# Attention and mixture-of-experts kernel: query-normalisation steps put ahead of softmax-denominator steps, and null-row copies moved behind the second exponential

## What was changed

Three parts. In windows 0 to 2 the tables are joined so that at a place with both kinds of step the query steps come first: `sq` and `y` before `hi_o` at (2, end) on ACT; on DVE `red` before `lo_o`, `norm` or `rr` at the places "end", and at (7, pre) `qn` 2 before `ev` 2, at (9, pre) `qn` 3 before `norm` 2. In windows 1 to 3 the null rows' second half is copied (`eh` 1) and split (`el` 1) behind the second exponential of the first iteration. For the next batch's x, the first transposes (`T` 0) move from iteration 2 to iteration 1 of the last window, with `xh` 0 and `xl` 0, and the first half's `xy` 0 and `xr` 0 move one place or one window ahead, so that the `xn` steps start earlier.

```diff
-PE_X = {(1, "mid"): (("TQo", 0),), (2, "mid"): (("TQo", 1), ("T", 0)), (3, "mid"): (("T", 1),), (3, "end"): (("T", 2),),
+PE_X = {(1, "pre"): (("T", 0),), (1, "mid"): (("TQo", 0),), (2, "mid"): (("TQo", 1),), (3, "mid"): (("T", 1),), (3, "end"): (("T", 2),),
...
-ACT_N = {(0, "mid"): (("eh", 0), ("eh", 1))}
+ACT_N = {(0, "mid"): (("eh", 0),), (0, "end"): (("eh", 1),)}
...
-ACT_E = {(9, "end"): (("xy", 0),)}
-ACT_X = {(2, "end"): (("xh", 0),), (3, "end"): (("xh", 1), ("xh", 2)), (4, "end"): (("xh", 3), ("xy", 1)), (5, "end"): (("xh", 4),),
+ACT_E = {(8, "end"): (("xy", 0),)}
+ACT_X = {(1, "end"): (("xh", 0),), (3, "end"): (("xh", 1), ("xh", 2)), (4, "end"): (("xh", 3), ("xy", 1)), (5, "end"): (("xh", 4),),
...
-DVE_N = {(0, "mid"): (("el", 0), ("el", 1))}
+DVE_N = {(0, "mid"): (("el", 0),), (0, "end"): (("el", 1),)}
...
-DVE_E = {(3, "mid"): (("xs", 0),), (4, "mid"): (("xs", 1),), (6, "mid"): (("xs", 2),), (7, "mid"): (("xs", 3),), (8, "mid"): (("xv", 0),)}
-DVE_X = {(0, "pre"): (("xr", 0),), (1, "pre"): (("xn", 0), ("xn", 1)), (1, "end"): (("xn", 2), ("xn", 3)),
-         (2, "end"): (("xl", 0), ("xs", 4)), (3, "pre"): (("xs", 5),), (3, "end"): (("xl", 1),), (4, "pre"): (("xs", 6), ("xs", 7)),
+DVE_E = {(3, "mid"): (("xs", 0),), (4, "mid"): (("xs", 1),), (6, "mid"): (("xs", 2),), (7, "mid"): (("xs", 3),), (8, "mid"): (("xv", 0),), (9, "mid"): (("xr", 0),)}
+DVE_X = {(0, "pre"): (("xn", 0),), (1, "pre"): (("xn", 1),), (1, "end"): (("xl", 0), ("xn", 2)),
+         (2, "end"): (("xn", 3), ("xs", 4)), (3, "pre"): (("xs", 5),), (3, "end"): (("xl", 1),), (4, "pre"): (("xs", 6), ("xs", 7)),
...
# ScalarE's windows
-                    table = together((ACT_TAIL if b else {}) if d == 0 else ACT_N, ACT_D)
+                    head = (ACT_TAIL if b else {}) if d == 0 else ACT_N
+                    table = together(head, ACT_Q, ACT_D) if d < 3 else together(head, ACT_D)
                     if d < 3:
-                        table = together(table, ACT_Q)
...
# VectorE's windows
-                    table = together((DVE_TAIL if b else {}) if d == 0 else DVE_N, DVE_D)
+                    head = (DVE_TAIL if b else {}) if d == 0 else DVE_N
+                    table = together(head, DVE_Q, DVE_D) if d < 3 else together(head, DVE_D)
                     if d < 3:
-                        table = together(table, DVE_Q)
```

## What the kernel has to compute

```python
q = (xn @ Wq).reshape(b, n, 16, 64).transpose(0, 2, 1, 3)
kv = xn @ Wkv                         # one k and v for all heads
q = l2norm(q) * q_scale
k = l2norm(k) * k_scale               # k, v with the null row in front
sim = einsum('bhid,bjd->bhij', q, k) * 8.0 + attn_bias
sim = where(causal, neg, sim)
attn = softmax(sim, axis=-1)
out = einsum('bhij,bjd->bhid', attn, v)
x = x + ln(out.reshape(b, n, 1024) @ Wout, g_out)
x = x + moe(x)
```

## Where the time went without the edit

| | |
|---|---|
| median of 3 runs | 2374.98 us (2374.36 to 2375.36) |
| profiled execution | 2375.28 us, its span 2373.5 us |
| PE busy | 2149.7 us (91%) |
| DVE busy | 1352.8 us (57%) |
| ACT busy | 905.0 us (38%) |
| set-up ahead of the first scores | about 0 to 193 us of the span |
| attention | about 193 to 1480 us |
| routing and experts | the rest |

### Its profile

How to read it: one execution, slowest core, us unless ns; L and a number is a source line. 1 busy time by engine, 2 the same in 40 slices (tenths; PEclk the granted TensorE clock), 3 DMA queues, 4 the chain that set the end, 5 groups by cost and what they waited for, 6 DMA issues and landing times. The chain is left out here.

```text
span 2373.5 us, 30882 instructions
## 1 busy us (share of the span) xinstructions
PE 2149.7 (91%) x10478; PEld 1473.4 (62%) x10479; DVE 1352.8 (57%) x2685; ACT 905.0 (38%) x1478; POOL 173.7 (7%) x205
## 2 busy tenths in 40 slices
PE   3457999999999999999999999994999999999998
PEld 2256666677666677666677666573885444444786
DVE  4735667776667776667776666666342222222466
ACT  2213555534554534554534554521112222222211
POOL 0300000000000000000000000004440000000244
PEclk9757999999999999999999999996999999999999
DMA  5124111124110124110124110025873222222576
GB/s 128 59 67 151 54 36 37 54 72 151 54 51 21 54 72 151 54 54 19 54 72 152 53 36 19 18 71 179 290 263 100 88 88 88 94 92 88 165 230 199
DMA packets 139071, 224.14 MB, mean 94 GB/s; under 512 B 19136, under 2 KB 68928, under 8 KB 136912
## 3 DMA queue, kind: packets, MB, share of 16 engines
q1 hardware_dynamic: 122256, 185.65, 24.1%
q0 software_dynamic: 10240, 33.56, 4.4%
q10 hardware_dynamic: 6464, 3.46, 0.6%
HBM read 142.87 MB, written 79.77 MB: 94 GB/s over the span
## 5 line engine op out<-in xcount | busy, mean ns | idle before, releaser
L876 PE MATMUL psV<-E,V 128*128 128x512 f32 (+3 forms) x1536 | 567.8, 504 | 0.0
L1094 DVE TENSOR_TENSOR E<-E,EB 128x1024 f32<-128x1024 f32 (+3 forms) x384 | 355.0, 955 | 161.6 <-ACT E L660 159.6
L660 ACT ACTIVATE E<-psS,negc 128x1024 f32<-128x1024 f32 (+1 forms) x320 | 323.8, 1023 | 237.3 <-PE psS L853 235.5
L876 PEld LDWEIGHTS psV<-E,V 128*128 128x128 f32 x1536 | 270.2, 194 | 185.2 <-issue 135.9
L853 PE MATMUL psS<-QT,KT 64*128 64x512 f32 (+3 forms) x2304 | 261.3, 362 | 6.1 <-ACT E L660 6.1
L1740 PE MATMUL m_G<-m_wgu,m_late 128*128 x576 | 259.1, 592 | 0.0
L1864 DVE TENSOR_TENSOR m_lh<-m_G,m_lh 128x256 f32<-128x256 f32 (+1 forms) x104 | 52.7, 507 | 358.3 <-ACT m_lh L1659 358.3
L853 PEld LDWEIGHTS psS<-QT,KT 64*128 64x128 f32 x2304 | 187.8, 189 | 72.6 <-issue 35.8
L899 PE MATMUL psQ<-Wst,xnTh 128*128 128x256 f32 x896 | 198.5, 320 | 37.0 <-DVE qn L1132 37.0
L1659 ACT ACTIVATE m_lh<-m_G 128x256 f32<-128x256 f32 (+1 forms) x104 | 46.8, 450 | 394.0 <-PE m_G L1740 216.5
L899 PEld LDWEIGHTS psQ<-Wst,xnTh 128*128 128x128 f32 x896 | 152.5, 206 | 66.4 <-DVE qn L1132 42.0
(11 more groups left out here) (310 smaller groups left out, 3436.0 us busy)
## 6 DMA issues: line engine op xcount, KB each, us to landing
EB<-bias_rows SPq DMA_DIRECT2D x32, 1024.0 KB, 5.8
sorted_rows<-zero SPq DMA_DIRECT2D x4, 4608.0 KB, 22.6
m_xq<-sorted_rows SPq DMA_DIRECT2D x72, 256.0 KB, 2.7
expert_rows<-m_yo SPq DMA_DIRECT2D x72, 256.0 KB, 2.0
Wst<-wq_parts SPq DMA_DIRECT2D x16, 1024.0 KB, 7.8
xtok<-in_x SPq DMA_DIRECT2D x8, 1024.0 KB, 8.7
xt<-in_x SPq DMA_DIRECT2D x32, 256.0 KB, 2.8
x_rows<-y SPq DMA_DIRECT2D x32, 256.0 KB, 2.0
```

Of the source, the lines that this page charges most:

```text
L660: act.activation(E[:, F % 4, :, 0:w], psS[F % 2][:, :, 0:w], ACT.Exp, bias=sb["negc"][:]).then_inc(e["exp_made"], 1)
L876: ins = pe.matmul(psV[:, h, q - 512 * c:q - 512 * c + w], V3[:, j, DH * (1 - h):DH * (3 - h)], E[:, F % 4, h, at:at + w], start=False, sto ...
L1094: ins = dve.tensor_tensor(E[:, F % 4, :, at:at + w], E[:, F % 4, :, at:at + w], EB[n % 2][:, :, q - P * j:q - P * j + w], ALU.mult)
```

## Measured

New time over old: 0.9752, so faster.

| | before | after |
|---|---|---|
| median of the runs | 2374.67 us (2367.44 to 2375.36, 4 runs) | 2313.73 us (2309.07 to 2320.57, 4 runs) |
| span of the profiled execution | 2373.5 us | 2307.3 us |
| granted clock over the span | 0.949 | 0.964 |

The ratio is 0.9752 (95% interval 0.9719 to 0.9786): the kernel became 61 us faster by the medians (51 to 67 us by the ratio's interval), where 34 us were forecast (2341 us, range 2334 to 2350). The direction and the place were right; the size was nearly twice as large.

A forecast was written before the change was run, and what follows sets the result against it. The prediction took TensorE to set the attention's pace, busy 345.7 of 367 us in one batch, so its idle time counts. Removing twelve waits gains 12 x (3.0 - 0.15), about 34 us: 2375 - 34 = 2341 us, range 2334 to 2350.

The forecast's parts named there:

- The direction and the place: Attention: faster by over 0.2%, chance 0.95; TensorE's largest idle piece is the query projection waiting for query scaling, 37.0 us.
- The idle time: Twelve query-preparing windows: scaling moved first fits VectorE's 2.54 us idle, gaining 12 x (3.0 - 0.15), about 34 us.
- TensorE's wait for the copy: Attention: the null-row product's wait for the numerator copy, 8.8 us before, may grow by the 2 us subtracted.
- The failed step: Whole kernel: only the idle-time gain is subtracted, 2375 - 34 = 2341 us.
- The way to the other side: Attention's 1,284 us: clock granted 0.93 instead of 0.96 adds about 38 us, about 2379 us; slower by over 0.2%, chance 0.02.
- The small parts: Last windows: null-row copies and earlier transposes move work between places where TensorE loses little; 2 us either way.

## Review

### Why the prediction was right in place and too small in size

**The main cause, as the runs show it.** On VectorE, in each of the twelve windows that prepare queries, the scaling of query step 2 stood behind a copy that could not start before TensorE finished its values. TensorE then waited 3.0 us for the scaling. With only this pair exchanged the kernel took 2310.69 us, 0.976 of the time before (0.9737 to 0.9783); the whole change took 2313.73 us, 0.9752 (0.9719 to 0.9786). With the whole change and only this pair turned back it took 2367.25 us, 0.9997 (0.9985 to 1.0009). So the pair is both enough and needed. It gains twice: TensorE's pauses go, and with them most of the stretches of lower clock behind them.

**The idle time: right for the pair.** It was forecast that the scaling fits into the 2.54 us in which VectorE idled, that the projection then follows at once and the copy runs beside it, and that a pause loses 3.0 - 0.15 us. With the pair alone exchanged, TensorE's idle time over two middle batches fell from 31.6 to 14.1 us, 2.9 us for each of the six pauses there; twelve make 35 us. TensorE's wait for the copy, forecast to grow by 2 us, grew from 8.8 to 11.7 us. In the trace after the whole change, the wait for the scaling is 0.8 us in all, and the next values start 0.1 us behind the end of the copy. With the whole change the idle time fell by less, 12.5 us over the two batches, as its other parts brought small waits of their own.

**The failed step: no term for the clock.** The sum took matmuls to last as long as before, 2375 - 34 = 2341 us. But TensorE's clock had been dropping to 1.2 GHz behind pauses: in the 6 us behind each of the twelve, the granted clock was 0.50 to 0.72 in eleven cases and 1.00 in one. Behind the pause that ended at 332.38 us it was 0.56 from 333 to 336 us, and a pair of 256-column matmuls took 0.63 us instead of 0.40. Over the two middle batches the clock was 0.97 before and 1.00 after the change, and the same matmuls were busy 678.4 us before and 657.9 after, 20.5 us less. The clock, which is given to 0.01, accounts for that: 0.03 x 710 = 21 us. That is more than the idle time saved there, 12.5 us.

**The size of that term by itself.** Twenty-four matmuls that nobody reads, put into each of the twelve pauses, left the pauses as long as they were (2.98 us from the start of the copy to the projection in both kernels) and made the kernel 24.6 us faster, 2345.64 us against 2370.22 (ratio 0.9905, 0.988 to 0.993, which is 17 to 28 us). The granted clock behind all twelve was 1.00. At a pause nothing that the kernel needs starts sooner there, so this is what keeping TensorE busy is worth. The trace with the pair alone exchanged says the same: over two of the four batches 17.5 us of idle time and 13.5 us of busy time went, which doubled makes about 35 and 27 us, 62 in all, where 60 were measured (2370.22 to 2310.69).

The Trainium skill, in "TensorE: Matmul & The Clock Gate", Part 1, says that the gate "is **not** DVFS" (the scaling of voltage and frequency with load) and that "the default state is throttled, and activity releases the throttle." By that rule a TensorE that pauses less is granted more, not less; the trace agrees, with 0.97 before and 1.00 after.

**The way to the other side had the wrong sign.** The prediction feared that a TensorE without pauses would be granted 0.93 instead of 0.96, for a time of 2379 us. The clock was looked at, and its effect worked out in the direction in which work costs clock. The 0.96 was the sign of clock already lost; the question to ask was what had taken the missing 0.04. The pause chosen as the example was the only one of the twelve with 1.00 behind it, which hid the answer.

**The small parts: nothing in sum, but not for the reason given.** The prediction allowed 2 us either way for the other reorderings, the null rows and the earlier x steps, as they move work between places where TensorE loses little. Together they are worth nothing beside the pair: with the pair turned back, the rest of the change gave 0.9997. Yet over the two middle batches they added about 5 us of idle time and took 5 to 7 us of busy time away, with the pair turned back or not. And the null rows' second half alone, moved in the kernel before, made it 12 us faster (0.995, 0.9934 to 0.9967). Over two middle batches it left idle time at 31.6 to 31.8 us and lowered busy time by 7.2 us, at 0.98 instead of 0.97, with 8 drops of the clock in place of 10. Why a few waits of about 0.5 us moved to other places save the clock there, and why all the other parts together with it save nothing, isn't settled by these runs; that they don't add is measured.

### What to carry to other kernels

When TensorE sets the pace and its granted clock is below 1.00 in a stretch full of matmuls, find what it did before each drop: a repeated pause costs its own length and the slow matmuls behind it, here about 35 and 25 us. Price a removed pause with both terms, and look at all the pauses, as not every one is followed by a drop. In an in-order queue, put the step that another engine needs ahead of one that must wait for that engine anyway.

### What of the hardware was not expected

Pauses of only 3.0 us, with TensorE otherwise waiting for little, were followed by a lower clock eleven times of twelve: 0.56 from 333 to 336 us, and 1.00 again from 336. In the kernel before, waits of 1.7 us and of 1.0 us had 0.72 and 0.73 in the 6 us behind them, but with the pair exchanged the same waits of 1.7 us had 1.00 behind them. So the length of a wait alone does not tell whether a drop follows, and what else decides it is open. Matmuls whose result is thrown away kept the clock, and paid for themselves though no wait got shorter: 24.6 us faster with 288 matmuls more. And changes that leave TensorE's idle time the same can still move its busy time, by 7.2 us over two batches (31.6 and 31.8 us idle): equal totals of idle time do not cost the same clock.
